# Two-layer graph attention on one core: the low part of the fourth product's operand made in PSUM by TensorE and copied out by ScalarE

**Profile.** One profiled execution on the slowest core, in us unless ns is written; L12 is line 12 of the kernel. 1 busy time (PEld: TensorE's weight loads), 2 busy tenths in 40 slices (PEclk: granted clock), 3 DMA queues, 4 the chain that ended last, 5 costly groups with the idle time before them and its releaser, 6 DMA issues.

```text
span 2123.5 us, 30056 instructions
## 1 busy us (share of the span) xinstructions
PE 1770.6 (83%) x10392; PEld 1745.2 (82%) x10392; DVE 1461.5 (69%) x3429; ACT 787.2 (37%) x2008; POOL 863.8 (41%) x845
## 2 busy tenths in 40 slices
PE   5999999999899999999999999979987798850000
PEld 4989999999899999999999999979987788840000
DVE  6864465433244455888888888778576878868995
ACT  1111111111111111444444676535453455554664
POOL 0017676771321232333433343334233533137773
PEclk9999999999999999999999999989988899965555
DMA  4437745544553464777777789879566765458995
GB/s 148 130 98 157 145 152 165 156 135 122 187 200 120 127 224 156 228 230 236 230 237 226 240 303 313 295 271 325 211 229 195 234 200 164 151 163 278 353 364 202
DMA packets 130868, 440.68 MB, mean 208 GB/s; under 512 B 25802, under 2 KB 25819, under 8 KB 130707
## 3 DMA queue, kind: packets, MB, share of 16 engines
q0 software_dynamic: 54944, 231.30, 34.1%
q1 hardware_dynamic: 74754, 204.62, 29.4%
q10 hardware_dynamic: 1008, 2.75, 0.4%
HBM read 297.10 MB, written 141.48 MB: 207 GB/s over the span
## 4 chain that ended last, share of the span: by engine, by line
PE 71%; DVE 16%; ACT 4%; issue 3%; DMA 3%; POOL 1%; DVEq 0%; ACTq 0%; POOLq 0%
PE psum L867 65%; PE psum L843 4%; DVE acc L1068 3%; DVE ring L1051 2%; DVE acc L1066 2%; ACT xone L780 1%; POOL ring L599 1%; PE psum L872 1%; DVE t_lo L941 1%; DMA ring<-h,pairs 1%; DVE xone L1096 1%; DVE st L1075 1%; DVE acc L1054 1%; DVE st L1076 1%; DVE t_lo L939 1%
## 5 line engine op out<-in xcount | busy, mean ns | idle before, releaser
L867 PE MATMUL psum<-w_hi,t_hi 128*128 128x384 f32 (+4 forms) x2988 | 1032.8, 346 | 67.5 <-DVE t_lo L941 28.8
L867 PE MATMUL psum<-w_hi,t_lo 128*128 128x384 f32 (+4 forms) x2988 | 1015.4, 340 | 0.0
L867 PE MATMUL psum<-w_lo,t_hi 128*128 128x384 f32 (+4 forms) x2988 | 1013.7, 339 | 0.0
L867 PEld LDWEIGHTS psum<-w_hi,t_hi 128*128 128x128 f32 x2988 | 576.4, 193 | 76.7 <-DVE t_lo L941 31.8
L867 PEld LDWEIGHTS psum<-w_lo,t_hi 128*128 128x128 f32 x2988 | 576.0, 193 | 0.0
L867 PEld LDWEIGHTS psum<-w_hi,t_lo 128*128 128x128 f32 x2988 | 575.1, 192 | 0.0
L951 DVE TENSOR_TENSOR hrow<-psum,bias 128x384 f32<-128x384 f32 (+1 forms) x316 | 173.1, 556 | 367.1 <-PE psum L867 362.8
L685 ACT ACTIVATE t_hi<-psum 128x384 fp32r<-128x384 f32 x356 | 154.6, 486 | 446.5 <-PE psum L867 269.2
L681 ACT CAST t_hi<-xrow 128x768 fp32r<-128x768 f32 x79 | 65.9, 835 | 441.3 <-PE psum L867 441.3
L599 POOL DMA_INDIRECT ring<-h,pairs x180 | 180.8, 1005 | 118.9 <-issue 58.6
L1068 DVE SCALAR_TENSOR_TENSOR acc<-ring,al,acc 128x768 f32<-128x768 f32 x219 | 223.5, 1021 | 7.7
(11 more groups left out here) (194 smaller groups left out, 1996.8 us busy)
## 6 DMA issues: line engine op xcount, KB each, us to landing
h<-hrow SPq DMA_DIRECT2D x190, 385.0 KB, 4.1
ring<-h SPq DMA_DIRECT2D x79, 385.0 KB, 5.9
xrow<-in_xt SPq DMA_DIRECT2D x76, 384.0 KB, 3.9
h<-hrow SPq DMA_DIRECT2D x50, 388.0 KB, 5.0
x<-xone SPq DMA_DIRECT2D x40, 384.0 KB, 6.1
xrow<-x SPq DMA_DIRECT2D x40, 384.0 KB, 6.6
raw<-in_L_gnn_W SPq DMA_DIRECT2D x24, 384.0 KB, 5.2
ring<-h,pairs POOLq DMA_INDIRECT x180, 6.5
```

What stands on the lines that cost most here:

```text
L867: ins = nc.tensor.matmul(ps_h[q % 2][:, half, c0:c1], a_[q % 2][:, k, :], b_[i][:, k, half * HC + c0:half * HC + c1], start=start, stop=stop)
```

**Starting point.**

- median of 3 runs: 2121.17 us (2120.78 to 2122.67)
- profiled execution's own time: 2125.18 us
- its span in the profile: 2123.5 us
- TensorE busy (share of the span): 1770.6 us (83%)
- VectorE: 1461.5 us (69%)
- ScalarE: 787.2 us (37%)
- GpSimd: 863.8 us (41%)
- granted clock, mean: 0.916

**Computes.**

```python
def _gat_layer(x, W, a_src, a_dst, b, src, dst, n_nodes):      # A, B
    h = x @ W
    e = leaky_relu((h @ a_src)[src] + (h @ a_dst)[dst], 0.2)
    m = segment_max(e, dst); w = exp(e - m[dst]); z = segment_sum(w, dst)
    return segment_sum(h[src] * (w / z[dst])[:, None], dst) + b

def gat_layer(x, W, a_src, a_dst, bias, src, dst, heads, out_c, concat):   # C, D
    h = (x @ W).reshape(n, heads, out_c)
    ...                       # the same softmax over incoming edges, by head
    return out + bias

x = layernorm(x + B(relu(A(x))))
x = layernorm(x + D(elu(C(x))))
```

**Change tried.** For items of kind C the low part is no longer made by VectorE. The six transposes are issued as matmuls with the transpose flag, which start accumulation at the first block of each PSUM bank only. TensorE then adds minus identity times t_hi onto the transposed values in PSUM, two matmuls of 384 columns, in step g for item g+1, between the first product half of item g and the transposes of item g+2. ScalarE copies the result to t_lo in two halves, in step g for item g+1, behind the eviction of item g's first half. The product of a C item waits for these copies. The three softmax buffers `al` become the same memory as `lk`, and a constant minus identity in fp32r is made once at the start.

```diff
--- before.py
+++ after.py
@@ -124,6 +124,10 @@
         return self.kind in "XAK" or (self.kind == "B" and L2 <= self.tile < J1) or self.kind == "C"
 
     @property
+    def peeled(self):
+        return self.kind == "C"
+
+    @property
     def kept(self):
         return self.kind in "BD" and self.tile < L2
 
@@ -188,6 +192,8 @@
     plan.last_q = {k: [it for it in plan.products if it.kind == k][-1] for k in "XABKC"}
     number(plan.products, "q", 2)
     number([it for it in plan.products if it.kind != "X"], "turn", 2)
+    number([it for it in plan.products if it.kind != "X" and not it.peeled], "lo")
+    number([it for it in plan.products if it.peeled], "peel")
     number([it for it in every if it.kind in "XA"], "evac_dve")
     number([it for it in plan.products if it.kind in "BKC"], "evac_act")
     number([it for it in every if it.softens], "soft", 3)
@@ -326,6 +332,7 @@
         three_halves = sb("f_three_halves", [P, 1])
         bias_hl = sb("bias_hl", [P, WW], F32R)
         pick_hl = sb("pick_hl", [P, 2, P], F32R)
+        minus_one = sb("minus_one", [P, P], F32R)
         far_mask = sb("far_mask", [P, MCOL[T1]])
         pairs = sb("pairs", [P, NCOL, 2], I32)
         idx_q = sb("idx_q", [P, NCOL], I32)
@@ -337,7 +344,7 @@
         lg = [sb(f"lg{i}", [P, 8 * NR]) for i in range(3)]
         lk = [sb(f"lk{i}", [P, 8 * NR]) for i in range(3)]
         ex = [sb(f"ex{i}", [P, 8 * NR]) for i in range(3)]
-        al = [sb(f"al{i}", [P, 8 * NR]) for i in range(3)]
+        al = lk
         top = [sb(f"top{i}", [P, 8]) for i in range(3)]
         zs = [sb(f"zs{i}", [P, 16]) for i in range(3)]
         st = [sb(f"st{i}", [P, 2, 6]) for i in range(4)]
@@ -409,7 +416,7 @@
                  "stat", "aggr", "var", "x1", "wsum", "stat2", "aggr2", "var2", "out2", "relu", "elu", "y",
                  "ready", "chain", "chain2", "const", "p_edge", "p_iota", "p_hot", "p_hist", "p_class", "p_tall", "p_tallf", "p_base", "p_diag",
                  "p_place", "p_pos", "p_where", "p_table", "p_facts", "p_perm", "p_gsrc", "p_pair", "p_load", "p_loadf", "p_idx", "p_take",
-                 "p_rows", "p_dve", "p_viol", "p_flag", "p_far", "b_in", "b_hl")
+                 "p_rows", "p_dve", "p_viol", "p_flag", "p_far", "b_in", "b_hl", "peeled", "peel")
         s = {n: sem("f_" + n) for n in names}
         s_slot = [sem(f"f_slot{i}") for i in range(SLOTS)]
         s_own = [sem(f"f_own{i}") for i in range(SLOTS)]
@@ -452,8 +459,10 @@
             q = it.no["q"]
             if it.kind == "X":
                 eng.wait_ge(s["xlo"], q + 1)
+            elif it.peeled:
+                eng.wait_ge(s["peel"], 2 * it.no["peel"] + 2)
             else:
-                eng.wait_ge(s["lo"], 2 * (q - NTILE) + 2)
+                eng.wait_ge(s["lo"], 2 * it.no["lo"] + 2)
 
         def stays(it):
 
@@ -685,6 +694,11 @@
                     nc.scalar.activation(t_hi[q % 2][:, 3 * h:3 * h + 3, :], turned(it.buf["turn"], h),
                                          ACT.Relu if it.kind == "A" else ACT.Copy).then_inc(s["hi"], 1)
 
+            def peeled_parts(it):
+                act.wait_ge(s["peeled"], it.no["peel"] + 1)
+                for h in range(2):
+                    nc.scalar.copy(t_lo[it.buf["q"]][:, 3 * h:3 * h + 3, :], turned(it.buf["turn"], h)).then_inc(s["peel"], 1)
+
             def evacuate(it, half):
                 p, h = ps_h[it.buf["q"]], hrow[it.buf["q"]]
                 if it.narrow and half == 0:
@@ -807,6 +821,9 @@
                 it = item(g)
                 if it is not None and it.kind in "BKC" and it.projects:
                     evacuate(it, 0)
+                it = item(g + 1)
+                if it is not None and it.peeled:
+                    peeled_parts(it)
                 it = item(g + 5)
                 if it is not None and it.softens:
                     n, b = it.no["soft"], it.buf["soft"]
@@ -840,8 +857,16 @@
                     pe.wait_ge(s["y"], it.no["elu"] + 1)
                     x = xone[it.buf["x1"]][:, :]
                 for k in range(KT):
-                    ins = nc.tensor.transpose(ps_t[b][:, k // 3, (k % 3) * P:(k % 3 + 1) * P], x[:, k * P:(k + 1) * P], ident[:, :])
+                    ins = nc.tensor.matmul(ps_t[b][:, k // 3, (k % 3) * P:(k % 3 + 1) * P], x[:, k * P:(k + 1) * P], ident[:, :],
+                                           start=k % 3 == 0, stop=k % 3 == 2, is_transpose=True)
                 ins.then_inc(s["turned"], 1)
+
+            def peel(it):
+                pe.wait_ge(s["hi"], 2 * (it.no["q"] - NTILE) + 2)
+                for h in range(2):
+                    ins = nc.tensor.matmul(ps_t[it.buf["turn"]][:, h, 0:HC], minus_one[:, :], t_hi[it.buf["q"]][:, 3 * h:3 * h + 3, :],
+                                           start=False, stop=True, skip_group_check=True)
+                ins.then_inc(s["peeled"], 1)
 
             def product(it, half):
                 q, i = it.no["q"], set_of(it)
@@ -915,6 +940,9 @@
                 mine = it is not None and it.projects
                 if mine and not it.narrow:
                     product(it, 0)
+                nxt = item(g + 1)
+                if nxt is not None and nxt.peeled:
+                    peel(nxt)
                 nxt = item(g + 2)
                 if nxt is not None and "turn" in nxt.no:
                     turn(nxt)
@@ -931,6 +959,8 @@
                     dve.wait_ge(s["xhi"], q + 1)
                     nc.vector.tensor_tensor(t_lo[q % 2][:, :, :], xrow[it.buf["xr"]][:, :].rearrange("p (k n) -> p k n", n=P),
                                             t_hi[q % 2][:, :, :].bitcast(F32), ALU.subtract).then_inc(s["xlo"], 1)
+                    return
+                if it.peeled:
                     return
                 for h in range(2):
                     dve.wait_ge(s["hi"], 2 * (q - NTILE) + 1 + h)
@@ -1238,6 +1268,7 @@
                     nc.vector.memset(pick_f[0:2, 0, :], 1.0)
                     link("p_dve", nc.vector.memset(pick_f[32:34, 1, :], 1.0))
                     nc.vector.tensor_copy(pick_hl[:, :, :], pick_f[:, :, :])
+                    nc.vector.tensor_scalar(minus_one[:, :], ident[:, :], -1.0, None, ALU.mult)
                     link("p_dve", nc.vector.tensor_copy(bias_hl[:, :], bias_f[:, :]))
                     link("p_dve", nc.vector.tensor_tensor(bias_l, bias_f[:, :], bias_hl[:, :].bitcast(F32), ALU.subtract))
                     for r in (0, 32):
```

**Predicted.** No single engine was taken to bound the fourth product's stage; waits alternate between product bursts and VectorE. Relief -15, clock -3, matmuls +7, high-part waits +4 sum to -7 us: 2114 us, range 2099 to 2130 us.

**After the run.** The edit cost 2.0% of the run time.

| | before | changed |
|---|---|---|
| median | 2120.98 us (2120.05 to 2122.67, 4 runs) | 2164.65 us (2160.31 to 2164.87, 4 runs) |
| profiled execution's own time | 2125.18 us | 2160.31 us |
| its span | 2123.5 us | 2158.5 us |

The ratio is 1.0198 (95% interval 1.0186 to 1.021): 2% slower, 43.7 us by the medians. The forecast of 2114 us missed in size and in direction.

The account below looks back on a forecast made before the run.

Parts of the forecast that it names:

- The copies are hidden under the transposes and the second product half: Fourth product's stage, ScalarE: two new copies per tile, 0.86 us, 34 us in all, hidden in a half idle engine.
- The way to the other side: ScalarE, in order, copies after exponentials and eviction; every second tile's product waits another 0.9 us, 18 us, giving 2132 us.
- VectorE's relief is worth 15 us: Fourth product's stage: subtractions leave VectorE, about 40 us busy; by their 4.2% chain share, 15 us saved.
- The matmuls cost 7 us, the waits for the high part 4 us: TensorE: 14 us of new matmuls, about half on the chain, 7 us; waits behind narrow tiles add 4 us.
- Fewer stops give back 3 us of clock: Fourth product's stage: fewer TensorE stops keep the granted clock, 0.89, a little higher, saving 3 us.
- the merged softmax buffers and the new transpose flags cost nothing: Sharing the softmax buffers' memory and the changed transpose flags were taken as free.

Follow-up runs that it names:

- The three groups of tiles: Changed kernel with the new way only for C items behind a full product, behind no product, or behind narrow or nothing: 2113.41, 2134.23, 2138.33 us.

**Why the prediction was wrong.**

**The main cause.** The changed kernel is 43.7 us slower mainly because the copy of the low part stands at the end of ScalarE's step, behind the eviction and the ELU or norm work, and TensorE's next product waits for it. With the copy put ahead of that work in the 24 steps that lack a first product half, and no instruction added or taken, the kernel took 2128.6 us instead of 2164.7: 36 of the 43.7 us. TensorE's stops in the stage fell from 58.0 us to 38.2, and its busy time by 8.9 us, most of it time at the lower clock. With the copy put ahead only in the 11 steps whose item makes no product, it took 2135.1 us: 29.6 us of the 36.

**"The copies are hidden under the transposes and the second product half": the step that failed.** The prediction put the 34 us of new copies on ScalarE at nothing, since the engine is half idle. They are hidden where the step has a full product: with the new way only for the 16 C items behind a full product the kernel took 2113.4 us, 7.2 us less than before. But 24 of the 40 C items stand behind something else. In a step whose item makes no product TensorE has 0.35 us of new matmuls and at most 0.66 us of transposes, while ScalarE, started by the end of the same product, evicts (0.5 us), computes the ELU (1.7 us) or the norm (2.5 us) and then copies (0.85 us). Each of the 11 such steps stopped TensorE, 1.9 to 2.9 us at a time, 26.1 us together. In a step of this kind before, VectorE had made the same part while the product was still running, and TensorE went from one product to the next in 0.75 us; in the changed kernel such a step took 3.34 us. The prediction took ScalarE's 50% busy time as room, and the place in the order decided: where a full product covered them, 15 of the 16 tiles together stopped TensorE for 0.7 us. (At the sixteenth TensorE stopped for 9.8 us, because the ELU of the tile that gathers ten rows stands ahead of the copy and waits for VectorE; TensorE stopped there before the change too.) The Trainium skill (PSUM — Partial Sum Buffer, Engine vs sequencer instructions) says that the queues of ScalarE and VectorE are strictly first in, first out; the trace agrees, as the copy begins at 1796.98 us, behind an ELU that nothing in it needs, although TensorE's part was done at 1795.2.

**The way to the other side was seen and under-sized.** The prediction named it, ScalarE reaching the copies only behind its exponentials and the eviction, as every second tile waiting another 0.9 us, 18 us in all, to 2132 us. 19 of the 40 tiles waited, so the count was right. One of the stops, 11.1 us, stands at the tile that gathers ten rows; the other 18 took 1.8 us in the mean (33.2 / 18), twice the 0.9 us, since the ELU or norm lies in them and not one copy only. It was left out of the sum, and at 2132 us it lay outside the stated range, which ended at 2130; in every step without a product it was the rule.

**"VectorE's relief is worth 15 us".** The relief came: VectorE was busy 34.5 us less in the stage, and TensorE's stops at VectorE fell from 48.2 us to 1.1. It was outweighed, because the copies brought 44.3 us of stops and the waits for the high part 11.6 us. With the new way only behind full products it paid: the stops fell by 13.1 us, and TensorE was busy only 2.2 us more.

**"The matmuls cost 7 us, the waits for the high part 4 us".** 80 matmuls at 0.175 us took 14.0 us, and the waits for the high part, all but one behind narrow items, 11.6 us. Both in the kernel before, with VectorE's work as it was, gave 2131.5 us, 10.9 us more. The sum of 11 us was right there, with a part of both hidden in stops that were there; the two terms cannot be told apart by it. It is a quarter of the loss. The failed step is not all. With the copies early the kernel still took 8 us more than before, and its trace has TensorE busy 15.3 us more (14.0 of it the new matmuls) for 10.0 us fewer stops. So with all 40 tiles changed the forecast gain of 7 us did not come even then: of the matmuls' 14 us the prediction had counted half.

**"Fewer stops give back 3 us of clock": wrong in sign.** The granted clock of the stage went from 0.89 to 0.88. The idle time of TensorE grew by only 9.8 us in the stage, but it came as 33 stops of mostly 1 to 3 us spread over the whole stage, where before 20 stops, two of them 10.1 and 9.0 us, held 48 us; that the spread of the stops is the reason was not tested. The matmuls at the lower clock rose from about 135 to about 200, from about 17 to 26 us of additional time. With the copies early it was about 15 us. A step behind a narrow item shows it (window, its length, TensorE busy, weight loads, VectorE, ScalarE, GpSimd, granted clock, DMA share, GB/s), in the changed kernel:

```profile
1801.60:1805.70 4.10, 4.10 (x27) 3.85 (x25) 2.14 (x6) 1.30 (x4) 0.00 (x0) 1.00 0.08 30
1805.70:1810.40 4.70, 3.28 (x27) 3.06 (x26) 4.36 (x11) 4.39 (x13) 0.00 (x0) 1.00 0.21 84
1810.40:1814.20 3.80, 3.75 (x13) 3.75 (x14) 3.53 (x7) 2.69 (x6) 1.72 (x1) 0.55 0.00 0
1814.20:1818.00 3.80, 3.80 (x23) 3.80 (x23) 3.26 (x12) 1.34 (x4) 2.96 (x3) 1.00 0.70 180
```

After stops of 0.96 and 0.50 us on either side of a narrow tile's transposes and 18 short matmuls, the granted clock is 0.55 of full speed, near the level of 1.2 GHz, for 3.8 us, in which 13 matmuls run and not 23. The Trainium skill (Perfetto Trace Analysis, Matmul Optimizations) asks for matmuls issued back to back, since the engine scales its power by use; this window agrees, while behind one stop of 1.99 us in the same trace the clock stayed at full speed.

**What stays open.** The three groups of tiles changed one at a time cost -7.2, +13.6 and +18.1 us, 24.5 together, the full change 43.7. By the traces TensorE's busy time adds up (24.1 us against 24.2) and the new stops nearly (59.5 against 56.9), but each group alone already removes about 23.5 of the 48.2 us of stops at VectorE, so that the relief is counted one and a half times. Why a part of the subtractions is enough for half of the relief was not tested. Nor is it known what a change of the 16 tiles behind full products together with early copies elsewhere would give. That the merged softmax buffers and the new transpose flags cost nothing was not tried alone; they are not behind the loss, as the kernel with both in place and 16 tiles changed was 7.2 us faster than before.

**What to carry to other kernels.**

When work moves to an engine that is half idle, look up its place in that engine's order and list what stands ahead of it in the same step, then hold that against what the waiting engine has to do in the same time, for each kind of step and not for the average one. Put a copy that TensorE waits for directly behind the hand-over that it needs, ahead of work with slack, or use the new way only for the tiles whose predecessor covers it.

**What was unexpected of the hardware.**

Stops of the same length did not cost the same. In two steps of the changed kernel without a product, TensorE did the same work (two new matmuls and six transposes), stopped for 1.99 us while ScalarE did the ELU and the copy, and then ran the same 18 matmuls. They took 3.39 us behind the one stop and 4.96 us behind the other:

```profile
1797.88 3.39 PE psum L892 x18
...
1810.45 4.95 PE psum L892 x18
...
1840.15 4.96 PE psum L892 x18
```

These are pieces of the chain of waits (start, length, what). As windows, with the stretch before each of the two (the granted clock is the third number from the end):

```profile
1794.71:1797.88 3.17, 1.18 (x10) 0.91 (x9) 0.70 (x1) 2.93 (x7) 1.43 (x2) 1.00 0.96 252
1797.88:1801.27 3.39, 3.39 (x19) 3.39 (x20) 3.07 (x11) 2.48 (x5) 0.00 (x0) 1.00 0.87 336
1836.99:1840.15 3.16, 1.17 (x9) 0.89 (x9) 0.70 (x1) 2.93 (x7) 0.95 (x1) 1.00 0.95 306
1840.15:1845.11 4.96, 4.96 (x19) 4.96 (x20) 4.64 (x13) 2.48 (x5) 0.99 (x1) 0.66 0.55 208
```

Up to the end of the stop the two are alike, TensorE busy 1.18 and 1.17 us at full clock; then the granted clock is 1.00 in one and 0.66 in the other. The 1.57 us between them is nearly as much as the stop itself. Behind a stop of 0.50 us, which followed a narrow tile's product, the 18 matmuls took 4.95 us (the piece at 1810.45 us). What decides it was not tested.
